# Shift rows of a grouped softmax attention: two rows a head copied by ScalarE, or eight rows spread by VectorE, with the bf16 parts of queries and keys made by GpSimd

## The edit

A group's shifts are laid out so that one product for each half of the queries gives 16 rows: eight of them hold the two parts for each of the four heads, and the other eight are zero. `NMB` becomes 128 x 2 x 24, with the eight shift columns at 8 to 15, and the products take 16 columns from column 8 (cross) or 0 (self). So a group has two products instead of eight, with 256 result columns instead of 1024. VectorE copies the 16 x 256 result to `QP[g]` and then spreads it over the columns of the other three heads; ScalarE copies nothing. The rows of `KP[g]` no longer hold ones everywhere: a pattern of ones and zeros, written once at the start, picks for each head its own two rows, eight rows for the cross phases and eight for the self phases. ScalarE writes only `REST` in fp32 for queries and keys, and GpSimd makes the high part as well as the middle and the low. In a0, the aggregation of the context statistics follows the statistics one tile later.

```diff
+def head_rows():
+    cross, own = [(h, h * S, (h + 1) * S) for h in range(1, G)], [(h, h * N, (h + 1) * N) for h in range(G)]
+    return [[(2 * h + 2, c0, c1, 1.0) for h, c0, c1 in cross] + [(2, G * N, S, 1.0)] +
+            [(8 + 2 * h + 2, c0, c1, 1.0) for h, c0, c1 in own],
+            [(2 * h, c0, c1, 0.0) for h, c0, c1 in cross] + [(8 + 2 * h, c0, c1, 0.0) for h, c0, c1 in own],
+            [(2, 0, G * N, 1.0)]]
...
-        NMB = [sb("NMB%d" % k, [128, 2 * G, 2], bf16) for k in range(2)]
+        NMB = [sb("NMB%d" % k, [128, 2, 24], bf16) for k in range(2)]
+        NMD = [NMB[k][:, :, 8:16].rearrange("p q (h i) -> p q h i", i=2) for k in range(2)]
...
+            def row_products(ph, g, out):
+
+                c = 8 if ph.cross else 0
+                for qt in range(2):
+                    last = nc.tensor.matmul(out[MR:MR + NR, qt * 128:(qt + 1) * 128], NMB[g % 2][:, qt, c:c + NR],
+                                            IDB[:, :], start=True, stop=True)
+                return last
...
-                    for half in range(2):
-                        for r in range(4):
-                            last = nc.tensor.matmul(MISC[ROWS_AT[half]:ROWS_AT[half] + 2, r * 128:(r + 1) * 128],
-                                                    NMB[g % 2][:, 4 * half + r, :], IDB[:, :], start=True, stop=True)
-                    last.then_inc(sem("misc_full"), 1)
+                    row_products(ph, g, MISC).then_inc(sem("misc_full"), 1)
...
                 if t == 0:
-                    use, pair = rows_at[ph.name, b, g]
-                    if use is not None and half:
-                        pe.wait_ge(sem("misc_free"), use + 1)
-                    else:
-                        pe.wait_ge(sem("rows_done"), pair + half + 1)
+                    pe.wait_ge(sem("rows_done"), rows_at[ph.name, b, g] + 1)
...
                 if role == "rows":
-                    g, half = el.group(int(name[-1]) + 1)[2], int(name[:3] == "low")
-                    act.wait_ge(sem("misc_full"), el.use(role, "r" + name[-1]) + 1)
-                    nc.scalar.copy(QP[g][MR:MR + 2, half * 2 * N:(half + 1) * 2 * N],
-                                   MISC[ROWS_AT[half]:ROWS_AT[half] + 2, :]).then_inc(
-                        sem("misc_free" if half else "rows_done"), 1)
                     return
...
-                        nc.scalar.activation(high, MISC[:, c:c + n], ACT.Identity, bias=w(ph.name + bias))
                         last = nc.scalar.activation(REST[:, r:r + n], MISC[:, c:c + n], ACT.Identity,
                                                     bias=w(ph.name + bias))
...
+            for k, step in enumerate(head_rows()):
+                dve.wait_ge(sem("keys_cleared"), k + 1)
+                for g in range(2):
+                    for rows, c0, c1, value in step:
+                        last = nc.vector.memset(KP[g][MR:MR + rows, c0:c1], value)
+                last.then_inc(sem("keys_cleared"), 1)
...
+            def spread_rows(g):
+
+                nc.vector.tensor_copy(QP[g][MR:MR + NR, N:G * N].rearrange("p (h q) -> p h q", q=N),
+                                      QP[g][MR:MR + NR, 0:N].unsqueeze(1).to_broadcast([NR, G - 1, N])).then_inc(
+                    sem("rows_done"), 1)
+
+            def copy_rows(ph, b, g):
+
+                full = full_at[ph.name, b, g]
+                dve.wait_ge(sem("rows_full"), full + 1)
+                nc.vector.tensor_copy(QP[g][MR:MR + NR, 0:N], MP[1][MR:MR + NR, 0:N]).then_inc(sem("rows_copied"), 1)
+                dve.wait_ge(sem("rows_copied"), full + 1)
+                spread_rows(g)
+
             def piece(el, role, name):
                 if role == "rows":
+                    use, g = el.use(role, name), el.group(int(name[1]) + 1)[2]
+                    dve.wait_ge(sem("misc_full"), use + 1)
+                    nc.vector.tensor_copy(QP[g][MR:MR + NR, 0:N], MISC[MR:MR + NR, 0:N]).then_inc(sem("misc_free"), 1)
+                    dve.wait_ge(sem("misc_free"), use + 1)
+                    spread_rows(g)
                     return
...
-                    wait_apart(dve, "stats_read", at("stats_read", b, t + 1))
-                    last = nc.vector.bn_aggr(MV[:, b, t, :], ST[:, t, :])
-                    if t == FULL:
-                        last.then_inc(sem("stats_done"), 1)
+                    for done in range(max(t - 1, 0), t + 1 if t == FULL else t):
+                        wait_apart(dve, "stats_read", at("stats_read", b, done + 1))
+                        last = nc.vector.bn_aggr(MV[:, b, done, :], ST[:, done, :])
+                        if done == FULL:
+                            last.then_inc(sem("stats_done"), 1)
...
                         rest = REST[:, r:r + n]
+                        nc.gpsimd.tensor_copy(dst[:, 0, c:c + n], rest).then_inc(sem("high_done"), 1)
+                        wait_apart(pool, "high_done", at("high_done", b, first + k + 1))
                         nc.gpsimd.tensor_tensor(rest, rest, dst[:, 0, c:c + n], ALU.subtract).then_inc(
                             sem("rest_done"), 1)
```

More of the change, by code:

```diff
@@ L28 @@
 MR = 96
-ROWS_AT = (MR, 64)
+NR = 16
 SCALE = float(HD) ** -0.5
@@ L53 @@
 SHORT = ["mean", "var", "q", "k0", "k1", "k2", "k3", "d", "e", "y"]
-NO_BANK = ["square", "norm", "ctx_scale", "ctx_norm"] + STATS + ["low%d" % g for g in range(NG)]
+NO_BANK = ["square", "norm", "ctx_scale", "ctx_norm"] + STATS
 PHASES = ("a0", "s1", "c1", "m1", "s2", "c2", "m2", "l3")
@@ L131, in __init__ @@
             squared=1, rstd_done=1, unit_done=1, normed=1 if self.mod else 0,
-            rest_done=units, mid_done=units, low_done=units,
+            high_done=units, rest_done=units, mid_done=units, low_done=units,
             ctx_loaded=0 if not self.cross else (16 if self.raw else 32),
@@ L193, in __init__ @@
                 for g in range(NG if nxt else NG - 1):
-                    pieces += [(g * ph.nt + ph.nt - 2, "rows", "r%d" % g), (g * ph.nt + ph.nt - 1, "rows", "low%d" % g)]
+                    pieces.append((g * ph.nt + ph.nt - 2, "rows", "r%d" % g))
         self.pieces = sorted(pieces, key=lambda x: x[0])
@@ L326, in build @@
         ph.misc_after = misc
-    rows_at, full_at, pairs, full = {}, {}, 0, 0
+    rows_at, full_at, done, full = {}, {}, 0, 0
     for ph in plan:
@@ L330, in build @@
             if ph.el["before"]:
-                rows_at[ph.name, 0, 0] = (None, pairs)
-                full_at[ph.name, 0, 0] = full
-                pairs, full = pairs + 2, full + 2
+                rows_at[ph.name, 0, 0], full_at[ph.name, 0, 0] = done, full
+                done, full = done + 1, full + 1
             for el in [ph.el["first"]] + [ph.el["middle"](i) for i in range(1, B - 1)] + [ph.el["last"]]:
@@ L336, in build @@
                     t_ph, t_b, t_g = el.group(g + 1)
-                    if ph.cross:
-                        rows_at[t_ph.name, t_b, t_g] = (el.use("rows", "r%d" % g), pairs)
-                        pairs += 1
-                    else:
-                        rows_at[t_ph.name, t_b, t_g] = (None, pairs)
+                    rows_at[t_ph.name, t_b, t_g] = done
+                    done += 1
+                    if not ph.cross:
                         full_at[t_ph.name, t_b, t_g] = full
-                        pairs, full = pairs + 2, full + 2
+                        full += 1
     def rows_before(ph, b, g):
         if g or b:
-            return rows_at[(ph.name, b, g - 1) if g else (ph.name, b - 1, NG - 1)]
-        return rows_at[ph.before.name, B - 1, NG - 1] if ph.before else None
+            return full_at.get((ph.name, b, g - 1) if g else (ph.name, b - 1, NG - 1))
+        return full_at.get((ph.before.name, B - 1, NG - 1)) if ph.before else None
     stream_total = {k: (ph.misc_after, ph.after().get("stream_done", 0) if not isinstance(ph, LastPhase) else 0)
@@ L691, in rows @@
                 for qt in range(2):
-                    last = nc.tensor.matmul(MB[2][0:2, qt * 128:(qt + 1) * 128], NMB[r][:, qt, :], IDB[:, :],
+                    last = nc.tensor.matmul(MB[2][0:2, qt * 128:(qt + 1) * 128], NMB[r][:, qt, 0:2], IDB[:, :],
                                             start=True, stop=True)
@@ L1242, in maximum @@
                     pe.wait_ge(sem("packed_loaded%d" % g), at("packed_loaded%d" % g, b, ph.c.per["packed_loaded%d" % g]))
-                elif j == 1 and rows_before(ph, b, g) and rows_before(ph, b, g)[0] is None:
-                    pe.wait_ge(sem("rows_done"), rows_before(ph, b, g)[1] + 2)
+                elif j == 1 and rows_before(ph, b, g) is not None:
+                    pe.wait_ge(sem("rows_copied"), rows_before(ph, b, g) + 1)
                 wait(pe, "max_done", at("max_done", b, g * ph.nm + j - 1))
@@ L1262, in shift_rows @@
                 pe.wait_ge(sem("shift_ready"), ph.c.at("shift_ready", b, g + 1))
[L1263 to L1268, removed]
+                row_products(ph, g, MP[1]).then_inc(sem("rows_full"), 1)
```

(46 more changed lines are left out.)

6 lines of the change are left out of this document (1 added, 5 removed).

## The program it belongs to

```python
q = (ln(x) @ Wq + bq).reshape(B, N, 16, 8)
k, v = heads(context or ln(x))            # 1601 or 256 keys
attn = softmax(einsum('bhqd,bhkd->bhqk', q, k) * 8 ** -0.5)
x = x + gate * (einsum('bhqk,bhkd->bqhd', attn, v) @ Wp + bp)
```

## Where the time went without the edit

| what | us |
|---|---|
| median of three runs | 6120.44 |
| the profiled execution | 6116.53 |
| its span in the trace | 6114.7 |
| TensorE busy (matmul) | 5496.7 (90%) |
| VectorE busy | 4071.9 (67%) |
| ScalarE busy | 4374.0 (72%) |
| GpSimd busy | 990.6 (16%) |
| ScalarE copies of shift rows, cross phases (L1364) | 380 of 0.578, 219.5 in all |
| ScalarE copies of shift rows, self phases (L1437) | 260 of 0.576 (they overlap in part), 137.9 in all |
| ScalarE high parts of keys (L1396) | 224 of 0.581, 130.2 in all |
| VectorE maxima, cross phases (L1589) | 3072 of 0.990, 2985.9 in all |

### One profiled run, no edit

How to read it: one execution, slowest core, us unless ns; L and a number is a source line. 1 busy time by engine, 2 the same in 40 slices (tenths; PEclk the granted TensorE clock), 3 DMA queues, 4 the chain that set the end, 5 groups by cost and what they waited for, 6 DMA issues and landing times.

```text
span 6114.7 us, 229584 instructions
## 1 busy us (share of the span) xinstructions
PE 5496.7 (90%) x101728; PEld 3464.1 (57%) x101728; DVE 4071.9 (67%) x6107; ACT 4374.0 (72%) x8158; POOL 990.6 (16%) x1660
## 2 busy tenths in 40 slices
PE   5999999999877899999999977789999999998998
PEld 3555555656444466666666444446666666655665
DVE  5777777777555677777777445567777777744443
ACT  3888887888666688888888656568888888863333
POOL 3122122121111111111111011112211221200000
PEclk9999999999999899999999989989999999999999
DMA  2222222222112222222222011122222222211110
GB/s 94 83 78 60 85 75 61 87 74 59 49 56 65 86 74 74 78 85 75 77 74 82 2 58 58 59 86 81 64 78 87 75 65 85 75 44 33 46 59 27
DMA packets 230104, 414.47 MB, mean 68 GB/s; under 512 B 23904, under 2 KB 131472, under 8 KB 228624
## 3 DMA queue, kind: packets, MB, share of 16 engines
q1 hardware_dynamic: 229136, 400.04, 21.9%
HBM read 316.81 MB, written 83.14 MB: 65 GB/s over the span
## 4 chain that ended last, share of the span: by engine, by line
PE 66%; ACT 13%; DVE 9%; issue 5%; DMA 3%; POOL 2%; SPq 1%; ACTq 0%; DVEq 0%; POOLq 0%
PE bank L1158 25%; PE bank L1279 14%; PE pair L1158 14%; ACT P L1426 6%; DVE MX L1589 5%; ACT KSF L1396 2%; PE bank L758 2%; PE bank L749 1%; ACT QP L1364 1%; PE pair L685 1%; DMA QP<-scr_q 1%; PE bank L1195 1%; DMA scr_ks<-KSF 1%; ACT REST L1397 1%; PE pair L522 1%
## 5 line engine op out<-in xcount | busy, mean ns | idle before, releaser
L1589 DVE TENSOR_REDUCE MX<-pair 128x2 f32<-128x802 f32 x3072 | 2985.9, 990 | 1043.2 <-PE pair L1158 1030.6
L1426 ACT ACTIVATE P<-bank 128x512 f32<-128x512 f32 (+1 forms) x5504 | 3183.3, 597 | 606.3 <-PE bank L1158 497.6
L1158 PE MATMUL bank<-QP,KP 128*32 128x256 bf16 (+2 forms) x40192 | 2260.7, 274 | 223.7 <-ACT P L1426 169.7
L1158 PE MATMUL pair<-KP,QP 96*32 96x401 bf16 (+2 forms) x25264 | 1837.8, 335 | 152.9 <-DMA QP<-scr_q 98.9
L1158 PEld LDWEIGHTS bank<-QP,KP 128*32 128x32 bf16 (+2 forms) x40192 | 1109.0, 96 | 1356.6 <-ACT P L1426 345.3
L1279 PE MATMUL bank<-P,VA 128*25 128x256 f32 (+1 forms) x22016 | 1737.6, 383 | 0.5 <-ACT P L1426 0.5
L1158 PEld LDWEIGHTS pair<-KP,QP 96*32 96x32 bf16 (+1 forms) x25264 | 773.3, 97 | 297.6 <-DVE MX L1589 140.2
L1279 PEld LDWEIGHTS bank<-P,VA 128*25 128x25 f32 (+1 forms) x22016 | 641.3, 104 | 136.3 <-issue 47.1
L1718 POOL COPY VA<-VN 128x416 f32<-128x416 f32 (+1 forms) x320 | 139.7, 437 | 2745.8 <-PE bank L1279 1529.6
L1593 DVE TENSOR_REDUCE MX<-pair 128x4 f32<-128x1024 f32 x256 | 312.0, 1223 | 343.2 <-PE pair L1158 342.2
L1698 POOL TENSOR_TENSOR REST<-REST,KSF 128x401 f32<-128x401 f32 (+1 forms) x224 | 203.7, 910 | 538.0 <-ACT REST L1397 538.0
(11 more groups left out here) (245 smaller groups left out, 4235.7 us busy)
## 6 DMA issues: line engine op xcount, KB each, us to landing
KP<-scr_k SPq DMA_DIRECT2D x768, 225.1 KB
QP<-scr_q SPq DMA_DIRECT2D x960, 48.0 KB
CN<-ctx_n SPq DMA_DIRECT2D x40, 768.0 KB
scr_k<-KSF SPq DMA_DIRECT2D x48, 600.8 KB, 3.4
scr_k<-KSF SPq DMA_DIRECT2D x48, 600.0 KB, 3.3
CT<-ctx_t SPq DMA_DIRECT2D x24, 800.5 KB, 4.4
KP<-scr_ks SPq DMA_DIRECT2D x128, 144.0 KB
scr_q<-QS SPq DMA_DIRECT2D x80, 192.0 KB, 2.1
```

The source lines that it names most:

```text
L1158: last = nc.tensor.matmul(out[c:c + m, :], lhsT[:, c:c + m], rhs, start=start, stop=stop)
L1426: nc.scalar.activation(P[v % 2][0:kt, half * 2 * N:(half + 1) * 2 * N], SC[half][0:kt, :], ACT.Exp, scale=SCALE).then_inc(sem("probs_full" ...
L1589: nc.vector.tensor_reduce(MX[:, r, c:c + 2], MP[j % 2][:, :].rearrange("p (t k) -> p t k", t=2)[:, :, 0:SPANS[0][1]], AX.X, ALU.max).then_ ...
```

## Measured

The kernel now needs 3.6% less time.

The changed kernel takes 5899.7 us, the median of four runs (5895.82 to 5902.15), against 6119.6 us for the kernel before. The ratio is 0.9642, 95% interval 0.9625 to 0.9659: 220 us faster. The forecast was 5985 us with a range of 5915 to 6065 us, so the direction was right, and the kernel is faster than the range allowed.

The account below looks back on a forecast made before the run. TensorE was taken to set the pace of the cross phases, most of the kernel. Terms -87 -130 +65 -10 +14 gave -148 us, or 5972 us; for partly overlapping gains it said 5985 us, range 5915 to 6065 us.

Parts of the forecast that it names:

- The sum for the cross phases: Cross phases: 87 us back from shift products, 130 us from ScalarE copies, 65 us given back for VectorE's copy and spread.
- GpSimd has room for the casts: Cross phases: GpSimd's extra casts of keys and queries are hidden there; no term of their own.
- The products of TensorE: Cross phases: six of eight shift products go, 0.46 us a group over about 190 groups, 87 us gained.
- The copies of the rows: Cross group ends: two ScalarE copies go, 0.7 us a group, 130 us; VectorE's replacement costs 0.3 to 0.4, 65 us.
- The self phases: s1 and s2: nothing gained on the query-to-maxima chain, rows about as late as before; -10 us for both.
- The start: Start, VectorE on the critical chain: the new pattern writes about 2.3 times as many columns, +14 us.
- The way to the other side: VectorE's late rows cost TensorE 1.3 us a group on 318 groups, giving 6170 us; chance of slower 0.08.

## Looking back

### Why the prediction had the direction right and the size too small

The forecast was 5985 us (-135 us), at best 5915 us, and the kernel took 5899.7 us (-220 us).

**The main cause.** In the cross phases the two exponentials of a tile (0.597 us each) fill 1.19 of the 1.22 us that a plain slot takes, so ScalarE has hardly any room, and most of what else it does there holds up exponentials that TensorE needs. In 600 us of c1 TensorE's products waited 26.4 us for exponentials before, and not at all after. With the rows copied and spread by ScalarE instead of VectorE in the cross phases the changed kernel took 6023.95 us, 124 us more. With the high bf16 parts of queries and keys made by ScalarE again it took 5953.4 us, 54 us more. The third part is VectorE's order of the context statistics in a0: with it undone the kernel took 5943.3 us, 44 us more. The rows changed alone, against the kernel before, gave 117 us.

**The step that failed.** The sum for the cross phases priced the shift rows only. Of the high parts it said that GpSimd has room for the casts, which is so in the cross phases, and it stopped there: it put the gain of ScalarE, which is rid of them, at nothing. ScalarE lost five activations of up to 0.60 us an element in the cross phases, 240 in all, and they stood ahead of an exponential. Slots with such a piece got shorter by 0.26 to 0.48 us; some gave it back in a later slot, and with the high parts on ScalarE again a0, c1 and c2 took 71 us more, the whole kernel 54 us. The new order of the statistics, shown in the diff, was in no term at all, and it is worth 44 us. The two omissions, 98 us, are more than the 85 us by which the forecast was off; what the forecast did price came to about 122 us (220 less 98), against its 135 us.

**The products of TensorE.** The forecast took six products fewer as 0.46 us a group in the cross phases, 87 us, because TensorE was busy for 559 of 600 us there. With six more products a group in the changed kernel, it got 40 us slower, and of that only 13 us in the cross phases. The slot with the products did change, by 0.30 us rather than 0.46, but TensorE then has to wait for the rows that VectorE brings, and 0.23 us of it was lost in the next slot. Here a saved piece of work on the busiest engine was worth only what was left once the next wait was met. In the self phases, where the forecast counted no such gain, it is 27 us (16.6 and 10.6).

**The copies of the rows.** The forecast took 130 us for the ScalarE copies, 0.7 us a group, and gave 65 us back for VectorE, 0.3 to 0.4 us a group, net 65 us. The second price was right: the products wait 0.37 us a group for VectorE's rows. The first was too small by the comparison of like with like: with ScalarE doing the copy and the spread (1.19 us a group, VectorE takes 0.98) the products wait 1.01 us a group, and the three cross phases take 121 us more. The waits from which the forecast took its 0.7 us (17.3 and 36.6 us in 600 us of a0) are waits of weight loads, which overlap the products. The products stood still for only 40.9 us in all of that window, and for 20.4 us of it they waited for exponentials; over 26 groups that is 0.78 us, so the price fits the right row too. In the kernel before, at the end of a group in c1, the products waited 0.22 and 0.47 us behind the two copies, 0.69 us, with eight shift products between them; the 1.01 us is with two. So products and copies overlap, and how the saving divides between them depends on which is put back first.

**The rows as a whole.** In the cross phases the rows changed alone gave 129.5 us, where the forecast has -87 -130 +65 = -152 us. So its sum was 15% too large, while the shares were wrong: taken one at a time from the changed kernel, the six products are worth 13 us and the engine 121 us. The products count for little because TensorE then waits for the rows. The mechanism of this part was the forecast one; that its sum came so near is in part luck. With the self phases and the start the rows came to 117 us, where the forecast has -148 us.

**The self phases.** The forecast was -10 us, because nothing would change on the chain from the queries over GpSimd, the store and the load to the next maxima, and the rows would arrive about as late as before. The two phases took 16 us longer (s1 +2.4, s2 +13.9), and both statements missed. The chain got longer: from ScalarE's first activation to GpSimd's last operation it takes 5.57 us before (1905.08 to 1910.65) and 6.03 us after (1873.94 to 1879.97). And the rows come later: from the first shift product to the first scores behind it it takes 1.05 us before (1908.48 to 1909.53) and 1.39 us after (1876.96 to 1878.35). In about 460 us of s1 the products waited 19.3 us for rows before and 56.1 us after. Two such waits, the first before and the second after:

```profile
1909.53 0.39 PE L1158 MATMUL bank<-QP,KP 128*128 128x256 bf16 x2 [0.45 <-ACT QP L1437]
...
1878.35 0.39 PE L1166 MATMUL bank<-QP,KP 128*128 128x256 bf16 x2 [1.11 <-DVE QP L1516]
```

With the rows changed alone, the two phases took 9.6 us more than before. With the high parts back on ScalarE they took 19 us less than in the changed kernel. These do not add up to the 16 us, and s2 differed by 6 us between traces with the same program. The granted clock is also lower in s2 after (0.87, before 0.89) and the same in s1 (0.90), which may be why two phases with one program lost such different times. How the 16 us divide is not shown.

**The start.** Forecast +14 us. VectorE's first operation on the sequences begins at 46.07 us, before at 32.32, so 13.75 us later, and the first exponential 11.1 us later. The size was right, with two errors that cancel: the pattern has 2.07 times the columns (13255 instead of 6404 in each of VectorE's two groups), not 2.3 times, and the 5.39 us of a memset leave out the pause of 1.28 us before the next one starts at 24.14 us. The timeline of VectorE at the start shows that a memset of ones is paid by columns, whatever the number of rows (first one of the kernel before, then two after):

```profile
17.46 5.39 DVE L1506 MEMSET KP<- 2x6404 bf16 x1 [1.39 <-issue]
...
16.46 1.39 DVE L1496 MEMSET KP<- 4x1601 bf16 x1 [0.39 <-DVE KP L1490]
18.13 1.39 DVE L1496 MEMSET KP<- 6x1601 bf16 x1 [0.28 <-issue]
```

**The way to the other side.** The danger named was that VectorE's copy and spread come late behind the 0.99 us reductions, at 1.3 us a group over 318 groups. They do come late, but the products wait only 0.37 us a group for them in the cross phases (10.7 us in 29 waits in 600 us of a0), and up to 1.11 us in the self phases. In the cross phases this replaces a longer wait for ScalarE. The 6170 us given for this case does not come out of its terms either: 1.3 us on 318 groups is 413 us, and with the gains of the sum (-87 -130 -10 +14) that makes about 6320 us.

What stays open: m1 took 2.0 us more, the first slot of an element in a cross phase 0.30 us more, and the rest behind c2 6.6 us less. In that rest the final layer took 547.1 us before and 540.4 us after; but it took 547.0 us again in the run with the rows by ScalarE, whose final layer is that of the changed kernel, so this is not tied to the change. No experiment was aimed at any of the three.

### What to carry to other kernels

When work moves from one engine to another, price both sides: what the new engine's chain pays, and what comes sooner on the engine that is relieved. Look on the relieved engine at what stands right behind the removed operation; if it is something that the busiest engine needs, and a plain tile leaves the relieved engine no room (here 1.19 of 1.22 us), even 0.5 us can count nearly in full, though that engine shows a busy share of 72%. Read such waits from the products' own lines, not from those of the weight loads. Time taken from the busiest engine itself counts only until its next wait, so look at which result it meets next. And give each hunk of a diff its own term, also one that only reorders two small operations.

### What the runs showed of the hardware that was not expected

**Waiting for one's own result.** A VectorE operation that waits for the operation right before it cost 0.25 us a time here: 1.03 us for two pairs of statistics and aggregation in step, 0.54 us when the aggregation came one tile later, and 44 us of the kernel's time. The Trainium skill, page "VectorE: DVE Perf Modes", section "The DRAIN you can't avoid", says that for chained copies a semaphore behind each costs nothing extra over one behind the last. The measurement here differs for another pair of operations: in both orders each aggregation waits for a semaphore, and what cost time was the wait for the result just before it. Putting one independent operation between the two removed it.

**The spread.** A bf16 copy of 16 x 768 within SBUF, with a source repeated for three heads, took 549 ns on VectorE, 827 ns on ScalarE. The Trainium skill, same page, sections "Side-by-side: where the cycles go for N=2048 bf16" and "The perf-mode tier table (the rule you actually need)", gives dense bf16 copies four elements a cycle and about 150 cycles of fixed time, from which I estimate 356 ns at that rate and 556 ns at two a cycle. The measured 549 ns lies at the rate of two. One shape alone cannot tell a lower rate from a longer fixed time, and no run tried another.

**The clock.** In a0 of the kernel before, TensorE waited for VectorE again and again (0.52, 0.73 and 0.97 us within 4 us), and in the next stretch the granted clock was 0.50, the lower of its two levels, 1.2 GHz:

```profile
1038.00:1043.00 5.00, 3.40 (x81) 1.74 (x72) 4.38 (x13) 1.79 (x3) 0.00 (x0) 1.00 0.01 3
1043.80:1046.20 2.40, 2.34 (x28) 1.26 (x32) 1.96 (x8) 1.19 (x3) 0.27 (x1) 0.50 0.04 7
```

In the changed kernel, with TensorE busy for 3.86 of 5.00 us in the same slots, the clock stayed at 1.00:

```profile
985.50:990.50 5.00, 3.86 (x96) 2.15 (x88) 4.96 (x15) 2.34 (x4) 0.00 (x0) 1.00 0.00 2
990.50:992.20 1.70, 1.60 (x40) 1.07 (x40) 1.70 (x8) 0.89 (x3) 0.28 (x1) 1.00 0.05 10
```

The trace has six such stretches at 0.50 in a0 before, none in a0 after, four with the rows changed alone, and six again with each statistic aggregated at once. Elements of a0 with one took about 92.5 us, the others about 91.5, so this is some 6 of the 98 us that a0 gained. The Trainium skill, page "TensorE: Matmul & The Clock Gate", section "HAM oscillation — how this bites in real kernels", describes a kernel in which TensorE's waits for DMA bring the lower clock back again and again. The traces agree as far as a fall to 0.50 stood behind a run of waits; here they were waits for VectorE.
